# Attention scores as 32-row tiles: each head in a quarter of the partitions

**Profile.** How to read it: one execution, slowest core, us unless ns; L and a number is a source line. 1 busy time by engine, 2 the same in 40 slices (tenths; PEclk the granted TensorE clock), 3 DMA queues, 4 the chain that set the end, 5 groups by cost and what they waited for, 6 DMA issues and landing times.

```text
span 203.7 us, 12959 instructions; the slowest of 8 cores (202.1 to 203.7 us)
## 1 busy us (share of the span) xinstructions
PE 190.2 (93%) x5920; PEld 161.6 (79%) x5920; DVE 146.0 (72%) x611; ACT 104.9 (52%) x359; POOL 12.7 (6%) x24
## 2 busy tenths in 40 slices
PE   8979999998999999999999999999999999999994
PEld 6746778767888888888888889888888888888763
DVE  1499877668777777787777777877777778877421
ACT  2477575360555445445555454455554544555282
POOL 5180610001000000000000000000000000000000
PEclk9999999999999999999999999999999999999999
DMA  2691000000000000000000000000000000000001
GB/s 73 129 286 27 5 0 2 3 0 6 3 3 2 0 0 0 0 0 0 2 2 0 0 0 0 0 2 0 0 0 0 0 2 0 2 0 3 3 0 39
DMA packets 1489, 3.01 MB, mean 15 GB/s; under 512 B 288, under 2 KB 800, under 8 KB 1472
## 3 DMA queue, kind: packets, MB, share of 16 engines
q1 hardware_dynamic: 1360, 2.69, 5.1%
q10 hardware_dynamic: 112, 0.11, 0.2%
HBM read 2.60 MB, written 0.20 MB: 14 GB/s over the span
## 4 chain that ended last, share of the span: by engine, by line
PE 63%; ACT 12%; issue 12%; DVE 6%; DMA 3%; POOL 2%; POOLq 1%; SPq 0%; DVEq 0%
PE image L1084 25%; PE image L1065 20%; PE sums L1099 9%; ACT ry L498 4%; ACT ry L496 4%; DVE hf L840 3%; ACT sums L504 3%; DMA vec<-in_vec 2%; ACT sums L502 2%; DMA wrow<-in_wrow 2%; PE image L1257 1%; POOL kb L360 1%; PE image L942 1%; PE image L1252 1%; PE sums L942 1%
## 5 line engine op out<-in xcount | busy, mean ns | idle before, releaser
L1065 PE MATMUL image<-hf,band 64*64 64x64 f32 x2352 | 60.7, 221 | 7.2 <-DVE hf L840 7.2
L1065 PEld LDWEIGHTS image<-hf,band 64*64 64x64 f32 x2352 | 51.9, 134 | 12.4 <-DVE hf L840 10.5
L1084 PE MATMUL image<-nf,band 64*64 64x64 f32 x2400 | 57.7, 221 | 0.0
L1084 PEld LDWEIGHTS image<-nf,band 64*64 64x64 f32 x2400 | 52.1, 134 | 1.8
L496 ACT ACTIVATE ry<-image 128x162 f32<-128x162 f32 (+1 forms) x96 | 26.2, 273 | 39.6 <-PE image L1065 38.1
L814 DVE SCALAR_TENSOR_TENSOR rt<-image,ry 128x162 f32<-128x162 f32 (+1 forms) x96 | 27.0, 281 | 20.6 <-ACT ry L498 18.1
L1099 PE MATMUL sums<-hf,con 128*64 128x64 f32 x600 | 33.1, 234 | 0.1
L498 ACT ACTIVATE ry<-ry 128x162 f32<-128x162 f32 (+1 forms) x96 | 29.3, 305 | 3.0
L840 DVE SCALAR_TENSOR_TENSOR hf<-sums,hf 128x128 f32<-128x128 f32 (+1 forms) x100 | 25.3, 254 | 6.0 <-ACT sums L504 5.4
L833 DVE SCALAR_TENSOR_TENSOR hf<-image,hf 128x128 f32<-128x128 f32 (+1 forms) x100 | 25.4, 254 | 5.8 <-PE image L1084 5.7
L1099 PEld LDWEIGHTS sums<-hf,con 128*64 128x64 f32 x600 | 23.6, 136 | 6.9 <-DVE hf L833 0.3
(11 more groups left out here) (188 smaller groups left out, 159.5 us busy)
## 6 DMA issues: line engine op xcount, KB each, us to landing
band<-in_band SPq DMA_DIRECT2D x1, 768.0 KB, 9.7
con<-in_con SPq DMA_DIRECT2D x1, 504.0 KB, 6.2
w<-in_w SPq DMA_DIRECT2D x1, 336.0 KB, 10.8
w<-in_w SPq DMA_DIRECT2D x1, 288.0 KB, 9.8
xw<-in_xw SPq DMA_DIRECT2D x1, 192.0 KB, 3.5
x<-in_x SPq DMA_DIRECT2D x1, 192.0 KB, 10.6
out<-out_t SPq DMA_DIRECT2D x2, 96.0 KB, 1.7
wqkv<-in_wqkv ACTq DMA_DIRECT2D x1, 108.0 KB, 3.7
```

Source lines behind the costliest of these rows:

```text
L1065: mm = nc.tensor.matmul(outer(out, dy, dx), band[rows, 1, c, n], square(hf[rows, j, c]), start=(n == 0), stop=(n == len(NEAR) - 1), skip_g ...
L1084: mm = nc.tensor.matmul(square(out), band[rows, 0, q, n], outer(nf[rows, j, q], dy, dx), start=(n == 0), stop=(n == len(NEAR) - 1), skip_g ...
```

**Starting point.**

- time, median of 3 runs: 205.72 us (205.28 to 206.12)
- time of the profiled execution: 205.45 us
- its span on the slowest core: 203.7 us
- spans of the 8 cores: 202.1 to 203.7 us
- busy: PE, PE weight loads, DVE, ACT, POOL: 190.2, 161.6, 146.0, 104.9, 12.7 us
- granted TensorE clock: 1.000 on each core

**Computes.**

```python
# block 0: windowed attention (8 heads of 12 channels, windows of 8x8 = 64 tokens), then an MLP
h = roll(rms(x) * norm1_w, (-4, -4)); win = windows(h)            # 4 windows of an image
q, k, v = split_heads(win @ w_qkv + b_qkv)
attn = softmax(einsum('whqd,whkd->whqk', q, k) / sqrt(12))        # 64 x 64 for each head and window
res = unroll(einsum('whqk,whkd->whqd', attn, v) @ w_proj + b_proj) + x
x = res + gelu(rms(res) * norm2_w @ w_mlp1 + b_mlp1) @ w_mlp2 + b_mlp2
# block 1: depthwise 3x3 convolution with power-of-two weights; block 2: a sigmoid gate
# block 3: layer norm, 25 iterations of a non-negative factorisation by grouped 3x3 convolutions
#          whose weights are |w| / max(sum |w|, EPS) over each output channel, then an MLP
```

**Change tried.** Queries and keys are projected from the normalised input (`xn`) with weights laid out so that each head has 32 rows of its own (12 used, 20 zero): four products of 256 columns for an image, each giving four heads in the four quarters of the partitions. The biases are added as the products are copied from PSUM to `qk`, by ACT and DVE in turn for image 0 and by ACT alone for image 1. The masked keys are gone. The scores are 32 products for each image, each of a 32-row tile with 64 columns, in four PSUM banks; DVE's maxima of an image wait for all scores of that image. The values of image 0 are copied by DVE. ACT takes the absolute value of the weights with its row sum, and DVE forms the reciprocal later, behind the maxima. The order of the products on PE is changed. Memory layouts of biases and weights follow.

```diff
-DVE_KEYS, ACT_KEYS = (3, 1), (2, 3)
-
+QUARTER = HEADS // 2
...
-        image = [ctx.enter_context(nc.psum_tensor(f"image{j}", [128, PAIRS, 512], F32)) for j in range(IMGS)]
-        bank = [image[i // PAIRS][:, i % PAIRS] for i in range(IMGS * PAIRS)]
-        bank += [ctx.enter_context(nc.psum_tensor(f"sums{j}", [128, 512], F32))[:, :] for j in range(IMGS)]
+        psum = ctx.enter_context(nc.psum_tensor("psum", [128, 8, 512], F32))
+        bank = [psum[:, i] for i in range(8)]
+        image = [psum[:, j * PAIRS:j * PAIRS + PAIRS] for j in range(IMGS)]
...
-        QK, VAL, SCORE, PROB, OUT, SUMS, PROJ, WTOT = (0, 1), (2, 3), (4, 5, 6, 7), (0, 1, 2, 3), (4, 6), (5, 7), (0, 1), 6
-        VAR_A, VAR_C = (6, 7), (0, 2)
+        QK, VAL, SCORE, PROB, OUT, SUMS, PROJ, WTOT = ((4, 5, 6, 7), (5, 6, 7, 4)), (4, 5), (0, 4), (0, 1, 2, 3), (4, 6), (5, 7), (0, 1), 6
+        VAR_A, VAR_C = (0, 1), (0, 2)
+        PARTS_OF_QK = (2, 0, 3, 1)
...
-            def queries(j):
-
-                act.wait_ge(S["b_qn"], j + 1)
-                nc.scalar.activation(qs[:, j, :], qs[:, j, :], ACT.Identity, bias=v(V_BQ)).then_inc(S["b_q"], 1)
-
-            def keys(j):
-
-                act.wait_ge(S["b_kn"], j + 1)
-                for h in range(DVE_KEYS[j], DVE_KEYS[j] + ACT_KEYS[j]):
-                    nc.scalar.activation(kb[:, j, h, :], ks[:, j, :], ACT.Identity, scale=v(V_HM + h), bias=bk_heads[:, h:h + 1]
-                                         ).then_inc(S["b_ka"], 1)
-
-            act.wait_ge(S["b_kh"], 1)
-            for j in range(IMGS):
-                queries(j)
-                keys(j)
+
+            def heads_copy(j, n):
+
+                act.wait_ge(S["b_qk"], 4 * j + n + 1)
+                part = PARTS_OF_QK[n]
+                bias = (V_BQ, V_BK)[part // 2] + part % 2
+                nc.scalar.activation(qk[:, j, part], bank[QK[j][n]][:, 0:PIX], ACT.Identity, bias=v(bias, 1, 128)).then_inc(S["b_qka"], 1)
...
-            def values(j):
-
-                act.wait_ge(S["b_v"], j + 1)
+            def values_of_image_1():
+
+                act.wait_ge(S["vb_zero"], 1)
+                act.wait_ge(S["b_v"], 2)
                 for e in range(2):
-                    nc.scalar.copy(own_values(j, e), made_values(j, e)).then_inc(S["b_va"], 1)
+                    nc.scalar.copy(own_values(1, e), made_values(1, e)).then_inc(S["b_va"], 1)
 
             def reciprocal_sums(j):
 
                 act.wait_ge(S["b_sums"], j + 1)
                 log_exp(rsum[:, j, :], bank[SUMS[j]][0:OUTR, 0:PIX], 0.0, -1.0, "b_ln", "b_rs", j + 1)
 
+            heads_copy(0, 0)
+            heads_copy(0, 2)
+            act.wait_ge(S["ld_wrow"], 16)
+            nc.scalar.activation(wabs[:, :], wrow[:, :], ACT.Abs, accum_out=wsum[:, 0:1]).then_inc(S["w_row"], 1)
+            for n in range(4):
+                heads_copy(1, n)
+            values_of_image_1()
             exps(0)
-            act.wait_ge(S["vb_zero"], 1)
-            values(0)
-            values(1)
             exps(1)
             transposed(0)
+            transposed(1)
             exps(2)
             exps(3)
             act.wait_ge(S["w_tot"], 1)
...
-            nc.vector.tensor_scalar(wqkv[:, :], wqkv[:, :], v(V_N1), None, ALU.mult).then_inc(S["w_fold"], 1)
-
-            dve.wait_ge(S["ld_wrow"], 16)
-            link(nc.vector.scalar_tensor_tensor(out=wabs[:, :], in0=wrow[:, :], scalar=-1.0, in1=wrow[:, :], op0=ALU.mult, op1=ALU.max))
-            link(nc.vector.tensor_reduce(wsum[:, 0:1], wabs[:, :], AX.X, ALU.add))
-            link(nc.vector.tensor_scalar(wsum[:, 0:1], wsum[:, 0:1], EPS, None, ALU.max))
-            nc.vector.reciprocal(wsum[:, 1:2], wsum[:, 0:1]).then_inc(S["w_inv"], 1)
-            nc.vector.tensor_scalar(bk_heads[:, :], v(V_HM, HEADS), v(V_BK), None, ALU.mult).then_inc(S["b_kh"], 1)
-
-            def scaled(j):
-
+            dve.wait_ge(S["wqk_zero"], 1)
+            nc.vector.tensor_scalar(wqk[:, :, 0:HD], wqkv[:, 0:2 * DIM].rearrange("p (h s) -> p h s", h=2 * HEADS), v(V_N1), None, ALU.mult
+                                    ).then_inc(S["w_fold"], 1)
+            nc.vector.tensor_scalar(wqkv[:, 2 * DIM:3 * DIM], wqkv[:, 2 * DIM:3 * DIM], v(V_N1), None, ALU.mult).then_inc(S["wv_fold"], 1)
+
+            def normalised(j):
                 dve.wait_ge(S["a_rs"], j + 1)
-                dve.wait_ge(S["b_qk"], j + 1)
-                for tile, at, done in ((ks, PIX, "b_kn"), (qs, 0, "b_qn")):
-                    nc.vector.tensor_tensor(tile[:, j, :], bank[QK[j]][0:DIM, at:at + PIX], sq[:, j, :], ALU.mult).then_inc(S[done], 1)
-
-            def keys(j):
-
-                dve.wait_ge(S["b_kn"], j + 1)
-                for h in range(DVE_KEYS[j]):
-                    ins = nc.vector.tensor_scalar(kb[:, j, h, :], ks[:, j, :], v(V_BK), v(V_HM + h), ALU.add, ALU.mult)
-                ins.then_inc(S["b_kb"], 1)
-
-            def for_values(j):
                 nc.vector.tensor_tensor(xn[:, j, :], xw[:, j, :], sq[:, j, :], ALU.mult).then_inc(S["a_xn"], 1)
 
-            scaled(0)
-            keys(0)
-            for_values(0)
-            scaled(1)
-            keys(1)
-            for_values(1)
+            def heads_copy(n):
+
+                dve.wait_ge(S["b_qk"], n + 1)
+                part = PARTS_OF_QK[n]
+                bias = (V_BQ, V_BK)[part // 2] + part % 2
+                nc.vector.tensor_scalar(qk[:, 0, part], bank[QK[0][n]][:, 0:PIX], v(bias, 1, 128), None, ALU.add).then_inc(S["b_qkd"], 1)
+
+            normalised(0)
+            normalised(1)
+            heads_copy(1)
+            heads_copy(3)
+            dve.wait_ge(S["vb_zero"], 1)
+            dve.wait_ge(S["b_v"], 1)
+            for e in range(2):
+                nc.vector.tensor_copy(own_values(0, e), made_values(0, e)).then_inc(S["b_vd"], 1)
 
             def maxima(k):
-                s3 = bank[SCORE[k]][:, :].rearrange("p (h n) -> p h n", h=HEADS)
-                dve.wait_ge(S["b_s"], k + 1)
-                nc.vector.tensor_reduce(mx[:, k, :], s3, AX.X, ALU.max).then_inc(S["b_mx"], 1)
+                j, p = divmod(k, 2)
+                s4 = psum[:, SCORE[j]:SCORE[j] + QUARTER, p * 128:p * 128 + 128].rearrange("p g (e n) -> p g e n", e=2)
+                m4 = mx[:, k, :].rearrange("p (g e) -> p g e", e=2)
+                dve.wait_ge(S["b_s"], j + 1)
+                nc.vector.tensor_reduce(m4, s4, AX.X, ALU.max).then_inc(S["b_mx"], 1)
                 dve.wait_ge(S["b_mx"], k + 1)
-                nc.vector.tensor_tensor(sx[:, k], s3, mx[:, k, :].unsqueeze(2).to_broadcast([128, HEADS, WTOK]),
-                                        ALU.subtract).then_inc(S["b_sub"], 1)
+                nc.vector.tensor_tensor(sx[:, k].rearrange("p (g e) n -> p g e n", e=2), s4,
+                                        m4.unsqueeze(3).to_broadcast([128, QUARTER, 2, WTOK]), ALU.subtract).then_inc(S["b_sub"], 1)
 
             maxima(0)
             maxima(1)
@@ -608,9 +594,7 @@
                 dve.wait_ge(S["b_pt"], k + 1)
                 nc.vector.tensor_copy(pt[:, k].rearrange("p h n -> p (h n)"), bank[PROB[k]][:, :]).then_inc(S["b_ptd"], 1)
...
-            transposed(1)
             transposed(2)
-            transposed(3)
...
             nc.vector.scalar_tensor_tensor(out=absw, in0=w9, scalar=-1.0, in1=w9, op0=ALU.mult, op1=ALU.max).then_inc(S["tap"], 1)
             nc.vector.tensor_scalar(man, w9, 0.0, None, ALU.is_gt).then_inc(S["tap"], 1)
             nc.vector.tensor_scalar(sg, w9, 0.0, None, ALU.is_lt).then_inc(S["tap"], 1)
+            dve.wait_ge(S["w_row"], 1)
+            link(nc.vector.tensor_scalar(wsum[:, 0:1], wsum[:, 0:1], EPS, None, ALU.max))
+            nc.vector.reciprocal(wsum[:, 1:2], wsum[:, 0:1]).then_inc(S["w_inv"], 1)
+            transposed(3)
             dve.wait_ge(S["ld_band"], 16)
             absolute_weights(0, 1)
...
-            def project(j):
-                if j == 0:
-                    pe.wait_ge(S["w_fold"], 1)
-
-                xf = xw[:, j, :]
-                nc.tensor.matmul(bank[QK[j]][0:DIM, PIX:2 * PIX], wqkv[:, DIM:2 * DIM], xf, start=True, stop=True)
-                nc.tensor.matmul(bank[QK[j]][0:DIM, 0:PIX], wqkv[:, 0:DIM], xf, start=True, stop=True).then_inc(S["b_qk"], 1)
+            def project(j, n):
+
+                part = PARTS_OF_QK[n]
+                heads = wqk[:, part * QUARTER:part * QUARTER + QUARTER].rearrange("p h s -> p (h s)")
+                nc.tensor.matmul(bank[QK[j][n]][:, 0:PIX], heads, xn[:, j, :], start=True, stop=True).then_inc(S["b_qk"], 1)
 
             def project_values(j):
-                pe.wait_ge(S["a_xn"], j + 1)
-
-                wv = wqkv[:, 2 * DIM:3 * DIM].rearrange("p (g e s) -> p g e s", g=HPAIRS, e=2)
+
+                wv = wqkv[:, 2 * DIM:3 * DIM].rearrange("p (e g s) -> p g e s", g=HPAIRS, e=2)
                 for w in range(NWIN):
                     for e in range(2):
                         at = w * DIM // 2
@@ -930,18 +915,16 @@
```

(137 more changed lines are left out.)

**Forecast.** The attention was taken as bound by a serial chain through all engines; 0.3 us from the scores and about 0.3 us from the weight sums made 0.6 us, passed on to the end: 206.3 us, range 205.1 to 207.5 us.

**After the run.** Run time went up by 1.8%.

The changed kernel is slower: its ratio to the kernel before is 1.0177, with a 95% interval of 1.0154 to 1.0200, so about 3.6 us more (205.72 times 0.0177). The runs that the ratio rests on lay between 208.47 and 210.83 us. A little of this is in the ratio all the same: in two of its four executions the slowest core had a mean granted clock of 0.992, and these took 209.66 and 210.83 us; the other two, with 0.999 or 1.000 on every core, took 208.47 and 209.03 us, 1.3 and 1.6% above 205.72.

A forecast was written before the change was run, and what follows sets the result against it.

The forecast's parts named there:

- the last step of the sum: From the attention's residual to the kernel's end: the 0.6 us delay was passed on unchanged, giving 206.3 us.
- Image 0's maxima begin 1.1 us earlier: Start of the attention: without masked keys image 0's scores are complete near 11.7 us, so DVE's maxima begin about 1.1 us earlier.
- The scores take 1.4 to 1.7 us for 64 records: Score products on PE: an image's 64 records take 1.4 to 1.7 us, against 1.94 us for the old ones.
- The fear that 32-row tiles hardly overlap: Score products, strongest way to a slower time: 32 take 3.4 us an image, kernel about 209 us; no separate chance.
- Image 1 gives the gain back; DVE idles 1.3 us: Image 1's scores end near 15.8 us, DVE idles 1.3 us, last subtraction ends near 18.5 us against 18.22 us.
- The late weight sums cost 0.3 us: Behind the maxima: the later reciprocal of weight sums makes PE's last sums wait, adding about 0.3 us.
- 0.6 us later, passed on to the end: End of attention: 0.3 us from scores and about 0.3 us from weight sums make it 0.6 us later, kernel end too.
- The forecast of the last reciprocal: End of the attention: the last reciprocal ends near 22.7 instead of 22.04 us.

**Why the prediction was wrong.**

The prediction was 206.3 us, 0.3% slower, with a range of 205.1 to 207.5 us. The ratio of 1.0177 puts the changed kernel near 209.4 us.

The main cause is that the new chain gains less ahead of the scores than it loses behind them. On every core the way from the first score product to the last event of the attention grew from 12.19 to 14.49 us, against a start that became 0.8 us shorter. Of these 2.3 us, 1.74 come before the last subtraction of the maxima, because image 1's scores are late, and 0.56 behind it. On some cores more was added: PE ran dry of instructions for 0.8 to 1.4 us in the middle of products that wait for nothing, and a small POOL operation took 1.08 us instead of 0.27, together 1.46 to 2.01 us on three of eight cores. The time of the kernel is that of its slowest core, so these three cores set the pace of the attention. The loop, whose code is the same, took 0.7 us more in the mean. Last, in two of the four executions behind the ratio the slowest core had a granted clock of 0.992.

What failed is the last step of the sum, which passed 0.6 us on to the end of the kernel and put everything else at nothing. Point by point:

- *Image 0's maxima begin 1.1 us earlier.* This held for the one core that it was read from and for no other. From the normalising factor to the first maxima the kernel before took 5.95 us on that core, its slowest, because its `wrow` load came late (7.81 us against 5.8 to 6.9) and DVE's weight sums stood ahead of the scaled keys. The other seven took 4.40 to 5.28 us. After the change it is 4.75 us on every core without a lower clock. So a typical core gained little here or nothing.
- *The scores take 1.4 to 1.7 us for 64 records.* Mis-sized the safe way: 0.91 us for image 1, and 0.49 us for each half of image 0. The fear that 32-row tiles hardly overlap did not come true. The Trainium skill, "TensorEngine Tiling (Array Packing)", section "Restrictions and Gotchas", says that row tiles raise the pressure on PSUM, since tiles that run together write to different banks. This kernel agrees: the scores of one image take four banks.
- *Image 1 gives the gain back; DVE idles 1.3 us.* Right: it idled 1.11 us. The last subtraction was forecast 11.6 us behind the factor and ended 11.35 us behind it; before it was 11.34 us on the untypical core and 9.8 to 10.7 us on the others. With image 1's projections and copies left out the idle time went, and the last subtraction ended 6.35 instead of 8.25 us behind the first score product. Another 0.7 us of that is image 0's own scores, which no longer had a projection between their halves.
- *The late weight sums cost 0.3 us.* About right as a size and incomplete as a mechanism. With the reciprocal moved ahead of the maxima and nothing else, cores without a stop gained 0.06 us. What the prediction did not see is the banks: the sums and outputs of image 0 go to banks 4 and 5, which hold image 1's scores until its last subtraction. Before, the first half of them, 0.65 us of PE's time, ran beside that subtraction; now both halves, 1.3 us, come behind it. Moving them to free banks alone gained nothing either (14.62 us), as PE then waited 0.49 us for POOL. Both together, with the `band` load held back as well, gave 13.98 us, so from the last subtraction on 5.73 us, against 5.68 us before the change.
- *0.6 us later, passed on to the end.* For an undisturbed core the sum was right: from the first square to the residual such cores took 19.96 to 20.81 us, the slowest core of before 19.65 us, which is 0.7 us in the mean. The forecast of the last reciprocal, 15.8 us behind the factor, was met by 15.82 us on three of them. But the time did not follow those cores. The step left out PE's blocks of instructions, the POOL operation, the loop and the clock, and of about 3.6 us it had 0.6.

What these parts are worth in the whole kernel's time is known only roughly. With the `band` load of 768 KB held back until image 1's scores were complete, the stop was gone on all cores, POOL's operation was back at 0.27 us, and the ratio was 1.0095 instead of 1.0177. With the reciprocal moved early instead, POOL's operation was at 0.27 us too but PE's stop stayed on four cores, and the ratio was 1.0090. There a stop of 1.36 us moved the residual by 0.93 us. Neither kernel had a core with a lower clock in the executions that count, so a part of both gains may be the clock's.

The stop of PE is a fetch of PE's code. It went away when the load was held back. It stands where one block of 256 records ends, in every trace (42 stops of over 0.4 us, all a multiple of 256 records apart, give or take one record), and on the four cores of the changed kernel that stopped PE went on 1.2 to 1.4 us behind the arrival of a 16,384-byte block on an instruction queue. The Trainium skill, "Runtime: NRT & Kernel Launch", section "Instruction fetch mechanics", says that an engine's instructions are brought in by DMA in blocks of 16 KiB, 256 instructions, and that crossing into a new block is mostly hidden. The block size agrees with the packets and with the spacing of the stops; the cost was not hidden on three of eight cores, 0.81 to 1.36 us. The kernel before comes to the same record at 19.6 to 21.4 us instead of 15.9 to 16.7, by when its block had arrived on every core.

The longer loop fits the same cause and was not isolated. Nearly all of it lies in the first two passes, 12.51 us against 11.85 us in the mean. Stops of over 0.4 us stand there on five cores of the changed kernel and on one core of the kernel before, all at the ends of blocks. PE's timeline on core 2 of after, and then on cores 7 and 3 of before; the 32 records that run through on core 7 are broken into 15 and 17 by a stop of 0.71 us in after, and core 3 of before is the one with a stop, of 0.42 us:

```profile
56.70 0.41 PE L1066 MATMUL psum<-hf,band 64*64 64x64 f32 x15
57.82 0.50 PE L1066 MATMUL psum<-hf,band 64*64 64x64 f32 x17 [0.71 <-issue]
```

```profile
55.47 0.68 PE L1065 MATMUL image<-hf,band 64*64 64x64 f32 x32
...
55.92 0.69 PE L1065 MATMUL image<-hf,band 64*64 64x64 f32 x30 [0.42 <-issue]
```

**What to carry to other kernels.**

Read every core before an estimate is built on one: a gain found on the slowest core may be that core's own bad luck, and the next core takes its place. A sum that comes out on undisturbed cores still says little of the slowest one. When a stage is rewritten to use more PSUM banks, ask which later products used to run beside it in those banks; when two chains have one length, undoing one of them gains nothing. Shorter work with more instructions can move a block of code into the time of the bulk loads, and an idle stretch inside products that wait for nothing is its mark. To be sure, count the engine's records from one stop to the next.

**What was not expected of the hardware.**

- PE's records of 16 columns took 33 ns each (120 in 3.97 us), those of 128 columns 121 ns (18 in 2.18 us): an eighth of the columns cost over a quarter of the time, and splitting a filler into small products made it longer, not equal.
- A POOL operation of 3 columns took 1.08 us instead of 0.27 where DVE began a run of operations on SBUF data 0.02 to 0.03 us behind it, on cores 3, 4 and 6 of after and on six cores of the kernel without image 1's projections. On all nine it ended within 0.03 us of DVE's run. Where DVE's run began 0.08 us or more behind it, it took 0.27 us. That DVE holds it up is inferred from these times.
- On core 1 of after the granted clock fell to 0.50, the 1.2 GHz level, from 6.8 to 20.5 us, after PE had been idle for 0.59 us at 4.20 and 1.10 us at 5.86; the residual came 25.8 us behind the first square, on the quiet cores 20.0 to 20.8 us. The second gap is new: the projections wait for the normalised input, and PE was idle there for 0.68 to 1.10 us on every core, where in the kernel before no core had a gap of over 0.15 us between its first product and 9.4 us. The other cores of after kept 2.4 GHz all the same. A core with a mean clock of 0.992 or less stood in 8 of the 23 executions of the changed kernel and of the four variants with all its work, and in none of the 21 of the kernel before and its variant with more products for which the clock of each core is on record (one further execution of the kernel before, with no clock on record, took 215.81 us). So the change seems to bring such falls; that the gap does it was not tested. The window on core 1 (us, then busy us of PE, PEld, DVE, ACT, POOL, then the clock):

```profile
6.80:20.40 13.60, 13.44 (x155) 9.61 (x156) 4.78 (x10) 5.19 (x13) 0.00 (x0) 0.50 0.59 161
```
